# Output transposes behind the large unit of a slot, another order of first loads and first linear layers, last norm's sum and scalings on VectorE

## The edit

The `heads` units go into the odd half of their slot and behind the units already there, so the order of a slot becomes shift, large unit, heads. The tables of batches 0 and 1 place tasks at other slots; batch 2 gets a table of its own for its linear layer's first units. TensorE and ScalarE wait at the start for `wq1`, `wk1` and their biases alone, and for the other early weights ahead of the first `v1`; `decay` is loaded by SyncE. The initial fills of `v2` and `power` move to GpSimd. For the last batch, sum and scalings of the last norm move from GpSimd to VectorE, and the store is cut into two halves.

```diff
              "o1": (-20, 0), "y01": (-19, 0), "y23": (-19, 1), "kc0": (-18, 0), "cv0": (-18, 0), "x0": (-17, 1),
-             "x1": (-16, 0), "cv1": (-16, 1), "qc0": (-15, 0), "kc1": (-15, 1), "qc1": (-14, 0),
+             "x1": (-16, 0), "qc0": (-15, 0), "cv1": (-15, 1), "kc1": (-14, 0), "qc1": (-14, 1),
              "stats01": (-19, 1), "stats23": (-18, 0), "aggr": (-18, 0), "root": (-18, 0), "apply01": (-18, 0),
              "apply23": (-18, 0),
-             "x_bias": (-21, 0), "x1_bias": (-17, 0), "load_xT": (-21, 1), "load_x": (-16, 0), "load_ctx": (-13, 0)}
-LIN_SECOND = {"q1": (-6, 1), "k1": (-5, 1), "v1": (-4, 1), "s0": (-3, 0), "s1": (-2, 0), "s23": (-1, 0),
-              "o1": (0, 1), "y01": (1, 0), "y23": (2, 0), "kc0": (2, 1), "x0": (5, 0), "x1": (5, 0), "qc0": (6, 1),
-              "cv0": (7, 1), "cv1": (8, 1), "kc1": (10, 1), "qc1": (11, 1),
-              "stats01": (2, 0), "stats23": (3, 0), "aggr": (3, 0), "root": (3, 1), "apply01": (4, 0), "apply23": (4, 1),
-              "x_bias": (-4, 0), "x1_bias": (24, 0), "load_xT": (-3, 0), "load_x": (5, 0), "load_ctx": (13, 0)}
+             "x_bias": (-21, 0), "x1_bias": (-17, 0), "load_xT": (-21, 1), "load_x": (-13, 1), "load_ctx": (-12, 0)}
+LIN_SECOND = {"q1": (-13, 0), "k1": (-13, 1), "v1": (-12, 0), "s0": (-6, 1), "s1": (-5, 1), "s23": (-4, 1),
+              "o1": (-3, 1), "y01": (-1, 1), "y23": (0, 1), "kc0": (2, 1), "x0": (4, 0), "x1": (5, 0), "qc0": (6, 1),
+              "cv0": (5, 1), "cv1": (7, 1), "kc1": (9, 1), "qc1": (10, 1),
+              "stats01": (0, 0), "stats23": (1, 0), "aggr": (1, 0), "root": (1, 1), "apply01": (2, 0), "apply23": (2, 1),
+              "x_bias": (-4, 0), "x1_bias": (24, 0), "load_xT": (-11, 0), "load_x": (3, 0), "load_ctx": (12, 0)}
+LIN_THIRD = {"q1": (-37, 1), "k1": (-36, 1), "v1": (-35, 1), "s0": (-33, 0), "s1": (-32, 0), "s23": (-31, 0),
+             "o1": (-31, 1)}
 LIN = {"q1": (-36, 1), "k1": (-35, 1), "v1": (-34, 1), "s0": (-27, 0), "s1": (-25, 0), "s23": (-24, 0),
...
             "apply23": (26, 0), "g_exp": (30, 0), "choose": (30, 1)}
-MID_SHORT = {"hT0": (19, 0), "hT1": (19, 1), "cy0": (20, 1), "cy1": (20, 1), "x2T0": (22, 1), "x2T1": (22, 1),
+MID_SHORT = {"hT0": (19, 0), "hT1": (19, 1), "cy0": (20, 1), "cy1": (20, 1), "x2T0": (22, 0), "x2T1": (22, 1),
              "k3c0": (23, 0), "q3c0": (23, 1), "gate": (24, 0), "k3c1": (27, 1), "q3c1": (28, 1), "v3a": (29, 1),
...
 def lin_table(n):
-    return LIN_FIRST if n == 0 else LIN_SECOND if n == 1 else LIN
+    return LIN_FIRST if n == 0 else LIN_SECOND if n == 1 else {**LIN, **LIN_THIRD} if n == 2 else LIN
...
         halves[2 * (4 * g - 2)].append(("shift", g))
-    for g in range(GROUPS):
-        halves[2 * (4 * g + 6)].append(("heads", g))
     for n in range(B):
...
             halves[lin_at(task, n)].append((task, n))
+    for g in range(GROUPS):
+        halves[2 * (4 * g + 6) + 1].append(("heads", g))
     assert max(len(units) for units in halves.values()) <= 2
...
     for n in range(B):
+        halves["pool"][lin_at("root", n)].append(("root", 0, n))
+        halves["pool"][mid_at("root", n)].append(("root", 1, n))
+        halves["pool"][last_at("root", n)].append(("root", 2, n))
+        for task in ("sum", "apply01", "apply23"):
+            halves["pool" if n + 1 < B else "dve"][last_at(task, n)].append((task, 2, n))
+        for task in ("apply01", "apply23"):
+            halves["act"][lin_at(task, n)].append((task, 0, n))
+            halves["act"][mid_at(task, n)].append((task, 1, n))
         for task in ("stats01", "stats23", "aggr"):
...
             halves["dve"][last_at(task, n)].append((task, 2, n))
-        halves["pool"][lin_at("root", n)].append(("root", 0, n))
-        halves["pool"][mid_at("root", n)].append(("root", 1, n))
-        for task in ("sum", "root", "apply01", "apply23"):
-            halves["pool"][last_at(task, n)].append((task, 2, n))
-        for task in ("apply01", "apply23"):
-            halves["act"][lin_at(task, n)].append((task, 0, n))
-            halves["act"][mid_at(task, n)].append((task, 1, n))
         halves["dve"][mid_at("choose", n)].append(("choose", 1, n))
...
 OTHERS = plan_others()
-EARLY = ("wq1", "wk1", "wv1", "bq1", "bk1", "bv1", "decay", "wo1", "bo1", "ident")
+FIRST = ("wq1", "wk1", "bq1", "bk1")
+EARLY = ("wv1", "bv1", "decay", "wo1", "bo1", "ident")
...
-        w_in, w_late, we_in = sem("w_in"), sem("w_late"), sem("we_in")
+        w_first, w_in, w_late, we_in = sem("w_first"), sem("w_in"), sem("w_late"), sem("we_in")
         scaled, we_cut, fills = sem("scaled"), sem("we_cut"), sem("fills")
...
         G_STEPS = 12
-        LATE = tuple(n for n in w if n not in EARLY and n != "we")
+        LATE = tuple(n for n in w if n not in FIRST + EARLY and n != "we")
         block = ctx.enter_context(nc.Block())
...
                 sp.wait_ge(part_low[name], e + 1)
+                if e == 0:
+                    sp.wait_ge(fills, 5)
                 if e >= RING:
...
             def output(n):
-                sp.wait_ge(ln_out[2], TB * (n + 1))
-                sp.dma_start(out[n:n + 1].rearrange("o (n p) d -> p (o n) d", p=P), x2[:, n % 2, :, :]).then_inc(y_out, 16)
-
-            sp.dma_start(W["wq1"][:], w["wq1"]).then_inc(w_in, 16)
+                if n + 1 < B:
+                    sp.wait_ge(ln_out[2], TB * (n + 1))
+                    sp.dma_start(out[n:n + 1].rearrange("o (n p) d -> p (o n) d", p=P), x2[:, n % 2, :, :]).then_inc(y_out, 16)
+                else:
+                    for h in range(2):
+                        sp.wait_ge(ln_out[2], TB * n + 2 * h + 2)
+                        sp.dma_start(out[n:n + 1, 2 * h * P:2 * h * P + 2 * P].rearrange("o (n p) d -> p (o n) d", p=P),
+                                     x2[:, n % 2, 2 * h:2 * h + 2, :]).then_inc(y_out, 16)
+
+            sp.dma_start(W["wq1"][:], w["wq1"]).then_inc(w_first, 16)
             load("load_xT", 0)
-            sp.dma_start(W["wk1"][:], w["wk1"]).then_inc(w_in, 16)
+            sp.dma_start(W["wk1"][:], w["wk1"]).then_inc(w_first, 16)
+            sp.dma_start(W["decay"][:], w["decay"]).then_inc(w_in, 16)
             load("load_x", 0)
...
                         load(task, n)
-            sp.wait_ge(y_out, 16 * B)
+            sp.wait_ge(y_out, 16 * (B + 1))
...
-            pe.wait_ge(w_in, 16 * len(EARLY))
+            pe.wait_ge(w_first, 16 * len(FIRST))
             for t in range(FIRST_HALF, LAST_HALF + 1):
                 s, h = t // 2, t % 2
+                if t == lin_at("v1", 0):
+                    pe.wait_ge(w_in, 16 * len(EARLY))
                 if t == lin_at("kc0", 0):
...
                     if s == 1:
-                        pe.wait_ge(fills, 3)
+                        pe.wait_ge(fills, 5)
                     values(s - 1)
...
+            for name in ("bq1", "bk1"):
+                act.dma_start(W[name][:], w[name]).then_inc(w_first, 16)
             for name in EARLY:
-                if name not in ("wq1", "wk1"):
+                if name != "decay":
                     act.dma_start(W[name][:], w[name]).then_inc(w_in, 16)
-            act.wait_ge(w_in, 16 * len(EARLY))
+            act.wait_ge(w_first, 16 * len(FIRST))
             for t in range(FIRST_HALF, LAST_HALF + 1):
...
+            def last_norm(task, n):
+
+                if task == "sum":
+                    dve.wait_ge(acc, 2 * MOE_ENTRIES * (n + 1))
+                    dve.wait_ge(heads_out, G * (PHASE["S", n] + 1))
+                    for h in range(2):
+                        nc.vector.tensor_tensor(x2[:, n % 2, 2 * h:2 * h + 2, :], heads[:, 2 * h:2 * h + 2, :],
+                                                x2[:, n % 2, 2 * h:2 * h + 2, :], ALU.add).then_inc(res_out[2], 1)
+                else:
+                    dve.wait_ge(ln_step[2], LN_STEPS[2] * (n + 1))
+                    for t in (0, 1) if task == "apply01" else (2, 3):
+                        nc.vector.tensor_scalar(x2[:, n % 2, t, :], x2[:, n % 2, t, :], mv[:, 2, t, 0:1], rstd[:, 2, t:t + 1],
+                                                ALU.subtract, ALU.mult).then_inc(ln_out[2], 1)
+
             def choose(n):
...
-            for n in range(2):
-                nc.vector.memset(v2[n][:], 1.0).then_inc(fills, 1)
-            nc.vector.memset(power[:], -0.5).then_inc(fills, 1)
             for side in range(SIDES):
...
                         choose(n)
+                    elif task in ("sum", "apply01", "apply23"):
+                        last_norm(task, n)
                     else:
...
+            nc.gpsimd.memset(power[:], -0.5).then_inc(fills, 1)
+            for n in range(2):
+                nc.gpsimd.memset(v2[n][:], 1.0).then_inc(fills, 1)
             pool.wait_ge(w_in, 16 * len(EARLY))
...
             for t in range(FIRST_HALF, LAST_HALF + 1):
```

## What the kernel has to compute

```python
def reference(x, ctx, ...):                    # x, ctx: (8, 512, 256)
    # 1. linear attention as a scan, memory of 128 x 128
    k, v, q = x @ Wk.T + bk, x @ Wv.T + bv, x @ Wq.T + bq
    out_t = state @ q_t;  state = 0.99 * state + 0.01 * outer(v_t, k_t)     # for each token t
    x = layernorm(x + outs @ Wo.T + bo)
    # 2. cross attention: 16 heads of 16, over ctx
    x = layernorm(x + softmax(q2 @ k2.T / 4) @ v2 @ w_o.T + b_o)
    # 3. self attention (16 heads of 16) plus a mixture of 8 experts, the best 2 of each token
    attn_out = softmax(q3 @ k3.T / 4) @ v3
    gate = softmax(x @ W_gate + b_gate);  combine = the 2 largest of gate, others 0
    moe_out = sum over e of combine[e] * (x @ W_experts[e] + b_experts[e])
    return layernorm(x + attn_out + moe_out)
```

## The kernel as it stood

| | before |
|---|---|
| median of 3 runs | 1397.92 us (1395.94 to 1398.07) |
| profiled execution: its own time, its span | 1397.38 us, 1395.6 us |
| mean granted TensorE clock, share of full speed | 0.966 |
| TensorE matmul busy | 1259.9 us (90%) |
| VectorE busy | 906.4 us (65%) |
| ScalarE busy | 775.0 us (56%) |
| GpSimd busy | 369.7 us (26%) |
| TensorE busy, granted clock, 0 to 60 us | 32.4 us; 1.00, 0.97, 0.76 in its three 20 us stretches |
| TensorE busy, granted clock, 300 to 600 us | 284.4 us, 0.99 |
| TensorE busy, granted clock, 1380 to 1396 us | 1.1 us, 0.50 |
| chain that ended last | PE 82%, DVE 8%, issue 4%, ACT 3%, DMA 1%, POOL 1% |

### Profiler output for the unedited kernel

How to read it: one execution, slowest core, us unless ns; L and a number is a source line. 1 busy time by engine, 2 the same in 40 slices (tenths; PEclk the granted TensorE clock), 3 DMA queues, 4 the chain that set the end, 5 groups by cost and what they waited for, 6 DMA issues and landing times.

```text
span 1395.6 us, 19257 instructions
## 1 busy us (share of the span) xinstructions
PE 1259.9 (90%) x6624; PEld 595.5 (43%) x6624; DVE 906.4 (65%) x1805; ACT 775.0 (56%) x1087; POOL 369.7 (26%) x438
## 2 busy tenths in 40 slices
PE   5688899999999999999999999999999989988994
PEld 3243344454444444444444444444444434443441
DVE  5367766566776667666766667666776676665660
ACT  1225654656556655656646565666556565654563
POOL 1301012231612224212422215212242115221253
PEclk9789989999999999999999999999999999998997
DMA  6803424124334124333422244343223333403300
GB/s 216 120 17 62 77 30 57 35 35 77 47 62 62 27 52 61 62 47 48 76 45 49 32 77 62 50 60 43 40 43 47 47 47 48 62 1 47 47 18 15
DMA packets 49824, 74.85 MB, mean 54 GB/s; under 512 B 8504, under 2 KB 20032, under 8 KB 49472
## 3 DMA queue, kind: packets, MB, share of 16 engines
q1 hardware_dynamic: 48576, 72.83, 33.0%
q10 hardware_dynamic: 1152, 0.79, 0.2%
HBM read 18.02 MB, written 4.19 MB: 16 GB/s over the span
## 4 chain that ended last, share of the span: by engine, by line
PE 82%; DVE 8%; issue 4%; ACT 3%; DMA 1%; POOL 1%; ACTq 0%; SPq 0%; POOLq 0%; DVEq 0%
PE ms L393 39%; PE op L393 17%; PE sc L393 15%; PE mx L393 9%; DVE maxes L791 5%; PE ms L412 2%; ACT probs L645 1%; DVE shift_r L760 1%; ACT x L663 1%; DMA w_ident<-in_ident 1%; ACT moe L638 1%; DVE stats L818 0%; DVE x1b L747 0%; DMA qs<-q_parts 0%; PE ms L497 0%
## 5 line engine op out<-in xcount | busy, mean ns | idle before, releaser
L791 DVE TENSOR_REDUCE maxes<-mx 128x1 f32<-128x512 f32 x1024 | 658.1, 684 | 392.4 <-PE mx L393 391.6
L645 ACT ACTIVATE probs<-sc 128x1024 f32<-128x1024 f32 x512 | 524.3, 1024 | 521.5 <-PE sc L393 516.9
L939 POOL TENSOR_TENSOR x<-x,moe 128x256 f32<-128x256 f32 x256 | 186.8, 730 | 668.4 <-ACT moe L638 642.9
L393 PE MATMUL op<-probs,v 128*32 128x512 f32 x2048 | 279.3, 618 | 2.2 <-ACT probs L645 1.1
L393 PE MATMUL sc<-qs,ks 50*128 50x512 f32 x1024 | 260.3, 505 | 10.3 <-ACT probs L645 9.6
L393 PEld LDWEIGHTS sc<-qs,ks 50*128 50x128 f32 x1024 | 96.6, 185 | 347.4 <-ACT probs L645 226.6
L393 PE MATMUL mx<-ks,qs 48*128 48x512 f32 x1024 | 212.3, 410 | 25.9 <-DVE maxes L791 13.7
L393 PEld LDWEIGHTS mx<-ks,qs 48*128 48x128 f32 x1024 | 100.2, 192 | 38.1 <-DVE maxes L791 21.0
L638 ACT ACTIVATE moe<-ms,comb 128x256 f32<-128x256 f32 x256 | 106.7, 472 | 15.3 <-PE ms L393 15.3
L393 PE MATMUL ms<-we_hi,x2T_hi 128*128 128x512 f32 x256 | 95.8, 455 | 11.8 <-DVE shift_r L760 11.3
L393 PEld LDWEIGHTS op<-probs,v 128*32 128x32 f32 x2048 | 40.6, 108 | 96.9 <-issue 95.2
(11 more groups left out here) (102 smaller groups left out, 1194.1 us busy)
## 6 DMA issues: line engine op xcount, KB each, us to landing
ks<-k_parts SPq DMA_DIRECT2D x192, 128.0 KB, 4.5
qs<-q_parts SPq DMA_DIRECT2D x192, 128.0 KB, 6.1
xT_s<-in_xT SPq DMA_DIRECT2D x8, 512.0 KB, 4.5
x_s<-in_x SPq DMA_DIRECT2D x8, 512.0 KB, 4.0
ctxT_s<-in_ctxT SPq DMA_DIRECT2D x8, 512.0 KB, 3.8
out<-x SPq DMA_DIRECT2D x8, 512.0 KB, 2.9
qs<-shift_r SPq DMA_DIRECT2D x128, 8.0 KB
probs<-in_we SPq DMA_DIRECT2D x1, 1024.0 KB, 8.0
```

Source lines behind the costliest of these rows:

```text
L393: return nc.tensor.matmul(dst, lhsT, rhs, start=first, stop=last, skip_group_check=True)
L645: nc.scalar.activation(probs[:, (2 * s + h) % 3, :, :], sc[:], ACT.Exp).then_inc(exp_out, 1)
L791: nc.vector.tensor_reduce(maxes[:, g % 2, at:at + 1], mx[:, i % 3, :], AX_X, ALU.max).then_inc(max_out, 1)
L939: nc.gpsimd.tensor_tensor(x2[:, n % 2, t, :], x2[:, n % 2, t, :], moe[:, k % 2, j * D:j * D + D], ALU.add).then_inc(acc, 1)
```

## Timing with the edit

Run time went down by 2.8%.

| | before | changed |
|---|---|---|
| median | 1396.93 us (1394.96 to 1398.07, 4 runs) | 1358.03 us (1355.54 to 1358.70, 4 runs) |
| ratio, 95% interval | | 0.972 (0.9702 to 0.9738) |
| span of the profiled execution | 1395.6 us | 1356.9 us |
| granted TensorE clock | 0.966 | 0.966 |
| TensorE busy | 1259.9 us | 1251.6 us |

What follows compares the result with a forecast made beforehand. The prediction took TensorE, busy for 90% of the span, to bound the kernel. From 1397.9 us it subtracted 40 us (steady part), 12 us (start) and 4 us (end), giving 1342 us, range 1325 to 1362 us.

Steps and rivals of the forecast that it cites:

- 40 us from the new order of the units: Steady part: nearly all 51 us of first waits behind shift return, less 11 us for new waits and later heads results.
- 12 us from the start: Start of the kernel: some 4 us from a shorter wait for early weights, 8 us from moving the next batch's first units.
- 4 us from the end: Last norm: sum and four scalings take 1.4 us each on VectorE, against 2.50 and 4.9 us on GpSimd; gain 4 us.
- earlier first matmul: Start of the kernel: TensorE's 13.2 us wait for the last early weight shrinks by some 4 us.
- the new placement of the first units: Early slots: the next batch's first units fill the 7.0 us wait for stacked queries and leave crowded slots; gain 8 us.
- new wait for the large unit's bank: Next slot's first unit: waits about 0.35 us where VectorE empties the bank, 0.1 us where ScalarE does; within 11 us taken.

## Review

### Why the prediction was right in its direction and 16 us too low

The forecast was 1342 us, in a range of 1325 to 1362 us; the kernel took 1358.0 us after 1396.9 us. It foresaw 40 us from the new order of the units, 12 us from the start and 4 us from the end. The order gave 31 to 36 us, the end 5.5 us, and the start gave nothing: its earlier first matmul was lost to the new placement of the first units, which was forecast to gain 8 us and in fact cost 6 to 9 us. This is the larger part of the miss. Stretches of the trace are named below by ScalarE's copies `oT<-op`, one for each of the 64 groups, which every kernel passes.

**Main cause: the order of shift, large unit and heads.** The main cause of the measured 38.9 us is that the large unit no longer waits for the bank of the shift unit, a wait of 51.3 us in 58 pieces over the span. The forecast said so. It held and is shown from both sides: with the new order alone the kernel before took 1365.5 us instead of 1396.6 us, and the changed kernel with only this order put back took 1393.7 us instead of 1358.0 us. So the order is worth 31 to 36 us, and the whole gain is 38.9 us. Between the copies of groups 12 and 48 the order alone accounts for all of the 19.6 us gained: with it the stretch took 704.2 to 704.3 us in four kernels, without it 723.8 us in three, whatever tables and first loads they had.

**The new wait for the large unit's bank: right in kind, mis-sized.** The forecast took 11 us of the gain back, because the next slot's first unit shares its bank with the large unit: 0.35 us where VectorE empties it, nearly nothing where ScalarE does. The 11 us in 58 slots would be 7 us in the 36 groups from 12 to 48. The traces show 22.1 us of new waits there, 0.61 us a group, 2.3 us of them for maxima. The longest of each kind were 0.6 us for key and query parts, 0.7 for the linear layer's scores, 1.3 for the heads at the end of a phase, and 0.3 for values. The forecast took its figure from one slot, a values unit, where about 0.3 us was indeed measured, and this is the cheapest case. A unit of keys passes through ScalarE (0.68 us, behind an exponential) and then VectorE (0.75 us, behind two maxima). That this is the cause was tested: with the large unit taken out ahead of maxima and exponential, 13.3 us of these waits went from the 36 groups, the waits for heads fell by 2.6 us, and the kernel took 1339.1 us instead of 1358.0 us, with VectorE as busy as before.

**A part that was not foreseen partly made up for it.** Counting only the waits, 32.1 us of old ones less 22.1 us of new ones gives 10 us in 36 groups, but 19.6 us came back. The other 9.5 us stand as matmul busy time, 686.2 against 676.7 us for the same 3716 matmuls at the same clock. One slot shows it: with the wait of 0.91 us it took 3.55 us from its shift unit to the next scores, with the new order and no wait 2.37 us, so 1.18 us came back. That the two misses, waits too small and returns too small, partly cancel is luck. The new waits did not cost so much extra time: when the large unit was taken out first, idle time in the 36 groups fell by 13.2 us and busy time by 1.8 us. Why the two kinds differ was not tested. The Trainium skill, Perfetto Trace Analysis, section Tensor Engine Instruction (MATMUL, LD_WEIGHTS), says that the profiler estimates the end of a matmul where those of other engines are observed; by that, a figure of busy time can hold time in which the array did not compute. The trace agrees in so far as the busy sum fell although the work did not.

**The start: the term had the wrong sign for the tables.** The forecast gave 4 us for the earlier first matmul and 8 us for the other placement of the first units. The first wait fell by 6.3 us (13.2 to 6.9 us). But the tables, which hold that placement, by themselves made the kernel before slower, 1404.1 against 1395.1 us, and the changed kernel took 1351.6 us with the old tables and 1358.0 us with the new (the intervals of these two overlap). The step that failed is that the moved units would fill a wait and leave crowded slots at no cost: up to group 0 they gained next to nothing, as their own bank was not free, and behind it they cost some 8 us in the traces. Two things are visible in the chain of waits. This is its piece around the first stacked queries in the changed kernel (start us, us, what):

```profile
43.35 6.55 DMA qs<-q_parts
49.93 0.69 ACT q_parts L600
50.65 0.76 DVE q_parts L723
51.45 6.67 PE ms L406 x20
```

The forecast let the first units of batch 1 fill the 7.0 us wait for the stacked queries. Only the first of them did. The second needs the bank of a query unit, which ScalarE empties only once the DMA has read the buffer that it writes to, so TensorE stood 4.85 us in front of it, and then its first matmuls ran at the lower level of its clock:

```profile
44.62 1.98 PE L406 MATMUL ms<-xT_s,w_wq 128*128 128x512 f32 x4
51.45 3.78 PE L406 MATMUL ms<-xT_s,w_wk 128*128 128x512 f32 x4 [4.85 <-DVE q_parts L723]
```

Both rows are four matmuls of 512 columns. During the first the granted clock was 1.00, which is 2.4 GHz, during the second 0.50, which is 1.2 GHz. The second thing comes later. Work moved forward out of the stretch between groups 4 and 12 did not shorten it, since TensorE met a wait of 4.67 us for another stack of queries (1.66 us with the old tables) and the clock fell: 186.3 us at 0.94 with the new tables, 181.9 us at 0.99 with the old. In the stretch ahead of it, groups 0 to 4, the moved work cost 3.7 us (70.63 against 66.89 us). These 8.2 us are 3.9 us of idle and 4.3 us of busy time. The profile with the old tables is 5.3 us ahead at group 0 already, but that cannot be laid to the tables: with the new tables and only the order of the units undone the same stretch took 100.8 us, against 100.5 us with the old tables. The Trainium skill, TensorE: Matmul & The Clock Gate, section What's actually happening, says that the clock is set by how busy TensorE has been recently and is throttled by default. By that, idle time at a wait is paid for twice, and the rows above agree (4.85 us of idle time, then 3.78 us for what had taken 1.98 us).

**What the other parts add up to.** With the order undone and all else of the change kept, the kernel stood at 0.9986 (0.9968 to 1.0004) of the kernel before, so tables, first loads and last norm cancel, where the forecast had 16 us. First loads and last norm together are worth 10.3 us (1404.1 us with the tables alone, 1393.7 us with these two parts added), against 8 us forecast; the tables cost 6 to 9 us, against 8 us to be gained. The traces give the end 5.5 us of the 10.3. With TensorE made to wait for all early weights again, the changed kernel was 3 us behind up to group 48, but 9.1 us slower by the medians. In its profile nearly half of the rest is one later wait for queries, 6.3 against 3.5 us, but profiles with the new first wait have such a wait too, so the rest stays open.

**The end: as forecast, slightly better.** The forecast was 4 us. GpSimd had taken 2.48 us for the two halves of the sum and 4.83 us for the four scalings; VectorE took 1.29 and 1.38 us. From the last `oT` copy to the end of the span it is 10.8 us instead of 16.3 us, 5.5 us less, and so in every trace: 10.8 us in the five kernels with the last norm on VectorE, 15.8 to 16.3 us in the three with it on GpSimd. No kernel had this part alone. The Trainium skill, GPSIMD Engine Reference, section 4.1 Engine selection, puts GpSimd at about half of VectorE's speed for elementwise work with two inputs and near line rate with one. The sum agrees (1.9 times), while the scalings, one tile and two columns of scalars, were 3.5 times slower on GpSimd, and there the measurement decides.

### What to carry to other kernels

When units of work share banks in turn, reordering them does not remove a wait for a bank but hands it to the unit two places on. Find out for each kind of unit who empties its bank and behind what, and size the new wait by the slowest kind and not by the one slot at hand. Here 32.1 us of waits went and 22.1 us of others came, and moving the take-out ahead of the work that could wait won another 15 us in the same stretch. Units moved into an early gap help only if their own bank is free in that gap, and a stretch that they leave behind may end in a wait for something else.

### What the runs showed of the hardware

- The same stretch of 36 groups was reproduced within 0.15 us by kernels that differ only elsewhere (704.25, 704.23, 704.19 and 704.34 us, and without the order 723.82, 723.76 and 723.77 us), while the granted clock stayed at 1.00.
- Spread between executions can go with the clock. With the old tables in the changed kernel four executions took 1346.8, 1347.6, 1355.6 and 1357.7 us at mean granted clocks of 0.975, 0.974, 0.968 and 0.966. It is not all of it: with the large unit taken out first, 1336.4 and 1344.3 us both had 0.964.
- Up to ScalarE's `oT` copy of group 0 the changed kernel and the one with only the order undone issue the same TensorE work. They took 105.7 us at a clock of 0.79 and 100.8 us at 0.85, so 5 us of the early part differ without a difference in the program, and the clock differs with them.
- One wait for stacked queries late in the kernel (it ends between 1235 and 1288 us) was 3.5 us in the profiles of the kernel before and the changed one, 4.9 us in one of the six others and 6.3 to 6.4 us in five.
